# Column vectors of the gated graph layer computed by rows, with new instruction sequences on all engines

## The edit

The stage g_c now takes the small weight (4 columns of its high and 4 of its low part) as the stationary side and both halves of x as the moving side, which gives rows of 8x256. ScalarE copies them to SBUF, and a new stage g_c_t multiplies them with an 8x4 selection matrix, which adds the high and low rows and turns them into columns. VectorE adds the bias as before. All four lists of stages are new; the list of TensorE is shown, those of the others are left out.

```diff
@@ -49,51 +49,51 @@
 
 ORDER = {
     "PE": [
-        ("g_ha_3_1", 1), ("g_ha_3_0", 1), ("d_k", 2), ("g_ha_t", 1), ("a_x_t", 0), ("g_gate_x", 1), ("d_q", 2),
-        ("g_gate", 1), ("d_scores_0", 2), ("d_v", 2), ("a_k", 0), ("d_scores_1", 2), ("a_q", 0), ("a_v", 0),
-        ("a_scores_0", 0), ("d_probs_0", 2), ("d_probs_1", 2), ("d_probs_2", 2), ("d_probs_3", 2), ("a_scores_1", 0),
-        ("d_values_0", 2), ("b_x_t", 1), ("a_probs_0", 0), ("a_probs_1", 0), ("d_values_1", 2), ("a_probs_2", 0),
-        ("a_probs_3", 0), ("a_values_0", 0), ("a_values_1", 0), ("d_out", 2), ("a_out", 0), ("b_m", 1), ("b_sem", 1),
-        ("g_adj_t", 0), ("b_q", 1), ("g_x_t", 0), ("b_k", 1), ("g_z_0", 0), ("b_unit_t", 1), ("g_c", 0),
-        ("b_scores_0", 1), ("g_wh_0", 0), ("g_z_1", 0), ("g_s_0", 0), ("b_cos_0", 1), ("g_wh_1", 0), ("g_s_1", 0),
-        ("b_transpose_0", 1), ("b_transpose_1", 1), ("b_transpose_2", 1), ("b_transpose_3", 1), ("g_wh_2", 0),
-        ("b_values_0", 1), ("g_z_2", 0), ("b_scores_1", 1), ("g_p_0", 0), ("g_s_2", 0), ("g_z_3", 0), ("b_cos_1", 1),
-        ("g_p_1", 0), ("b_transpose_4", 1), ("g_wh_3", 0), ("b_transpose_5", 1), ("b_transpose_6", 1), ("g_s_3", 0),
-        ("b_transpose_7", 1), ("g_p_2", 0), ("b_values_1", 1), ("g_hf", 0), ("b_out", 1), ("g_ha_0_1", 0),
-        ("g_ha_0_0", 0), ("g_ha_1_1", 0), ("g_ha_1_0", 0), ("g_p_3", 0), ("g_ha_2_0", 0), ("g_ha_2_1", 0),
-        ("d_x_t", 1),
+        ("b_transpose_6", 2), ("b_transpose_7", 2), ("g_p_3", 1), ("b_values_1", 2), ("g_ha_2_1", 1), ("g_ha_3_1", 1),
+        ("b_out", 2), ("g_ha_2_0", 1), ("g_ha_3_0", 1), ("g_hf", 1), ("g_ha_t", 1), ("g_gate_x", 1), ("a_x_t", 0),
+        ("d_x_t", 2), ("g_gate", 1), ("d_q", 2), ("d_k", 2), ("d_v", 2), ("d_scores_0", 2), ("d_scores_1", 2),
+        ("a_v", 0), ("a_k", 0), ("a_q", 0), ("d_probs_0", 2), ("d_probs_1", 2), ("a_scores_0", 0), ("d_probs_2", 2),
+        ("a_scores_1", 0), ("d_probs_3", 2), ("d_values_0", 2), ("d_values_1", 2), ("a_probs_0", 0), ("a_probs_1", 0),
+        ("b_x_t", 1), ("a_probs_2", 0), ("a_probs_3", 0), ("a_values_0", 0), ("a_values_1", 0), ("d_out", 2),
+        ("a_out", 0), ("b_m", 1), ("b_q", 1), ("b_sem", 1), ("g_x_t", 0), ("g_adj_t", 0), ("b_k", 1), ("g_c", 0),
+        ("g_wh_0", 0), ("g_c_t", 0), ("g_z_0", 0), ("b_unit_t", 1), ("g_wh_1", 0), ("b_scores_0", 1), ("g_z_1", 0),
+        ("g_s_0", 0), ("g_wh_2", 0), ("b_cos_0", 1), ("g_z_2", 0), ("b_transpose_0", 1), ("g_s_1", 0), ("g_p_0", 0),
+        ("b_transpose_1", 1), ("b_transpose_2", 1), ("g_z_3", 0), ("b_transpose_3", 1), ("g_wh_3", 0),
+        ("b_values_0", 1), ("g_s_2", 0), ("b_scores_1", 1), ("g_s_3", 0), ("g_p_1", 0), ("g_ha_0_0", 0),
+        ("g_ha_0_1", 0), ("b_cos_1", 1), ("g_p_2", 0), ("g_ha_1_0", 0), ("b_transpose_4", 1), ("b_transpose_5", 1),
+        ("g_ha_1_1", 0),
     ],
...
@@ -586,7 +586,7 @@
         G.adj_bf_ready = signal("l1_adj_bf")
         G.wh_psum, G.wh_f = signal("l1_wh_psum", HG), signal("l1_wh_f", HG)
         G.wh_hi, G.wh_sb = signal("l1_wh_hi", HG), signal("l1_wh_sb", HG)
-        G.c_psum, G.c_sb = signal("l1_c_psum"), signal("l1_c_sb")
+        G.c_psum, G.c_sb = signal("l1_c_psum", 2), signal("l1_c_sb", 2)
         G.z_psum, G.z_hi, G.z_sb = signal("l1_z_psum", HG), signal("l1_z_hi", HG), signal("l1_z_sb", HG)
         G.s_psum, G.tanh = signal("l1_s_psum", HG), signal("l1_tanh", HG)
         G.a_f, G.a_hi, G.a = signal("l1_a_f", HG), signal("l1_a_hi", HG), signal("l1_a", HG)
@@ -615,7 +615,10 @@
         G.w_f, G.w_g, G.w_g2 = (split_sb(f"g_w_{n}", [P, T, DIM]) for n in ("f", "g", "g2"))
         G.b_wh, G.b_gate = sb("g_b_wh", [P, HG * DIM]), sb("g_b_gate", [P, DIM])
         G.b_z, G.b_c = sb("g_b_z", [P, T, HG]), sb("g_b_c", [P, HG])
-        G.w_c = split_sb("g_w_c", [P, T, HG])
+        G.w_c_rows = sb("g_w_c", [P, T, 2 * HG], F32R)
+        G.w_c = G.w_c_rows[:, :, 0:HG], G.w_c_rows[:, :, HG:2 * HG]
+        G.c_rows = plain(20)[0:2 * HG, 0, :]
+        C.sel = sb("sel", [2 * HG, HG])
 
 
         S = Names()
@@ -779,6 +782,7 @@
 
         def dve_setup(dve):
             done, halves = [0], [0]
+            dve.tensor_tensor(C.sel[:, :], C.ident[0:2 * HG, 0:HG], C.ident[0:2 * HG, HG:2 * HG], ALU.add)
 
             def source(n, width, inner):
                 src = banks[n % 8][:, 0:width]
@@ -966,11 +970,17 @@
 
             def g_c(g):
                 pe.wait_ge(G.x_t_sb.sem, G.x_t_sb.at(g))
+                for kc in range(T):
+                    for half in range(2):
+                        last = pe.matmul(BA[2][0:2 * HG, 0:NODES], G.w_c_rows[:, kc, :], G.xt[half][:, kc, :],
+                                         start=(kc == 0 and half == 0), stop=(kc == T - 1 and half == 1))
+                last.then_inc(G.c_psum.sem, 1)
+
+            def g_c_t(g):
+                pe.wait_ge(G.c_sb.sem, G.c_sb.at(g, 1))
                 for it in range(T):
-                    for kc in range(T):
-                        last = pe_product(pe, BA[2][:, it * HG:(it + 1) * HG],
-                                          part(G.xt, slice(None), kc, slice(it * P, (it + 1) * P)),
-                                          part(G.w_c, slice(None), kc), kc == 0, kc == T - 1)
+                    last = pe.matmul(BA[2][:, NODES + it * HG:NODES + (it + 1) * HG], G.c_rows[:, it * P:(it + 1) * P],
+                                     C.sel[:, :], start=True, stop=True)
                 last.then_inc(G.c_psum.sem, 1)
 
             def g_z(g, h):
@@ -982,7 +992,7 @@
             def g_s(g, h):
                 pe.wait_ge(G.z_sb.sem, G.z_sb.at(g, h + 1))
                 if h == 0:
-                    pe.wait_ge(G.c_sb.sem, G.c_sb.at(g))
+                    pe.wait_ge(G.c_sb.sem, G.c_sb.all(g))
                 else:
                     pe.wait_ge(G.tanh.sem, G.tanh.at(g, h))
                 pe_node_major(pe, BA[2], G.zt[h % 2], G.xt).then_inc(G.s_psum.sem, 1)
@@ -1058,6 +1068,8 @@
                     g_z(g, int(stage[4:]))
                 elif stage == "g_c":
                     g_c(g)
+                elif stage == "g_c_t":
+                    g_c_t(g)
                 elif stage.startswith("g_s_"):
                     g_s(g, int(stage[4:]))
                 elif stage.startswith("g_p_"):
@@ -1208,7 +1220,7 @@
             def g_s(g, h):
                 act.wait_ge(G.s_psum.sem, G.s_psum.at(g, h + 1))
                 if h == 0:
-                    act.wait_ge(G.c_sb.sem, G.c_sb.at(g))
+                    act.wait_ge(G.c_sb.sem, G.c_sb.all(g))
                 if h >= 2:
                     act.wait_ge(G.a.sem, G.a.at(g, h - 1))
                 elif later(g):
@@ -1248,6 +1260,11 @@
                     g_z(g, int(stage[4:]))
                 elif stage.startswith("g_s_"):
                     g_s(g, int(stage[4:]))
+                elif stage == "g_c":
+                    act.wait_ge(G.c_psum.sem, G.c_psum.at(g, 1))
+                    if later(g):
+                        act.wait_ge(G.ha_psum.sem, G.ha_psum.all(g - 1))
+                    act.activation(G.c_rows, BA[2][0:2 * HG, 0:NODES], ACT.Copy).then_inc(G.c_sb.sem, 1)
                 elif stage.startswith("g_a_"):
                     g_a(g, int(stage[4:]))
                 elif stage.startswith("g_p_"):
@@ -1377,12 +1394,13 @@
                     g_wh(g, int(stage[5:]))
                 elif stage.startswith("g_z_"):
                     g_z(g, int(stage[4:]))
-                elif stage == "g_c":
-                    dve.wait_ge(G.c_psum.sem, G.c_psum.at(g))
+                elif stage == "g_c_t":
+                    dve.wait_ge(G.c_psum.sem, G.c_psum.all(g))
                     if later(g):
                         dve.wait_ge(G.tanh.sem, G.tanh.all(g - 1))
                     for it in range(T):
-                        last = dve.tensor_tensor(G.c[:, it, :], BA[2][:, it * HG:(it + 1) * HG], G.b_c[:, :], ALU.add)
+                        last = dve.tensor_tensor(G.c[:, it, :], BA[2][:, NODES + it * HG:NODES + (it + 1) * HG], G.b_c[:, :],
+                                                 ALU.add)
                     last.then_inc(G.c_sb.sem, 1)
                 elif stage.startswith("g_a_"):
                     g_a(g, int(stage[4:]))
```

More of the change, by code:

```diff
@@ L65 @@
     ],
     "ACT": [
[L67 to L71, removed]
[4 rows of a table removed]
+        ("a_x_t", 1), ("d_x_t", 3), ("g_gate", 2), ("d_q", 3), ("d_k", 3), ("d_exps_0", 3), ("d_exps_1", 3),
@@ L76 @@
+        ("d_exps_2", 3), ("d_exps_3", 3), ("a_k", 1), ("a_q", 1), ("d_probs_0", 3), ("d_probs_2", 3), ("a_exps_0", 1),
+        ("a_exps_1", 1), ("a_exps_2", 1), ("a_exps_3", 1), ("a_probs_0", 1), ("a_probs_2", 1), ("a_o_copy", 1),
+        ("b_x_t", 2), ("g_x_t", 1), ("b_k", 2), ("g_c", 1), ("b_q", 2), ("g_z_0", 1), ("b_unit_t", 2), ("g_wh_0", 1),
[5 rows of a table added]
     ],
     "DVE": [
-        ("b_factors", 2), ("b_copy_5", 2), ("b_copy_7", 2), ("g_p_2", 1), ("g_a_3", 1), ("b_scale", 2), ("b_sum", 2),
```

(16 more changed lines are left out.)

## The program it belongs to

```python
x = layernorm(x + L0(x, adj))   # a: attention, 4 heads
x = layernorm(x + L1(x, adj))   # g
x = layernorm(x + L2(x, adj))   # b
x = layernorm(x + L3(x, adj))   # d: attention, 4 heads

def L1(h, adj, W, bW, attn, A_w, fc_w, g1_w, g2_w, gbias):
    Wh = einsum('bni,hoi->bhno', h, W) + bW[None, :, None, :]
    e = einsum('bhno,hop->bhnp', Wh, attn)
    scores = einsum('bhnp,bhmp->bhnm', e, Wh)
    A_mat = tanh(where(adj[:, None, :, :], scores, 0.0))
    hp = relu(einsum('bhnm,bhmo->bhno', A_mat, Wh))
    cat = transpose(hp, (0, 2, 1, 3)).reshape(hp.shape[0], hp.shape[2], -1)
    ha = cat @ A_w.T
    hf = h @ fc_w.T
    coeff = sigmoid(hf @ g1_w.T + ha @ g2_w.T + gbias)
    return hf * coeff + ha * (1.0 - coeff)
```

## The kernel as it stood

| | |
|---|---|
| Time, median of 3 runs | 2783.31 us (2779.02 to 2783.71) |
| Profiled execution | 2784.76 us |
| Its span | 2782.9 us |
| TensorE (PE) busy | 2662.1 us, 96% |
| Weight loads (PEld) busy | 2332.1 us, 84% |
| VectorE (DVE) busy | 1972.8 us, 71% |
| ScalarE (ACT) busy | 1398.4 us, 50% |
| GpSimd (POOL) busy | 908.0 us, 33% |
| Chain of waits that ended last | TensorE 69%, VectorE 21%, issue 5%, ScalarE 3% |

### Profiler output for the unedited kernel

The page is one execution under the profiler, slowest core; times in us unless marked ns, Lnnn a source line. Parts: engine busy times, 40 slices in busy tenths (PEclk is TensorE's granted clock), DMA queues, the critical chain, the costliest instruction groups (busy, mean ns, idle before and its releaser), DMA issues.

```text
span 2782.9 us, 62595 instructions
## 1 busy us (share of the span) xinstructions
PE 2662.1 (96%) x21777; PEld 2332.1 (84%) x21777; DVE 1972.8 (71%) x6629; ACT 1398.4 (50%) x3861; POOL 908.0 (33%) x979
## 2 busy tenths in 40 slices
PE   8799999999999999999999999999999999999985
PEld 7788888888888888888898888888888889888873
DVE  2367777778777767777777777777877777777764
ACT  1355445555454545544555545554554554554542
POOL 1223233432323333323343233333332434332331
PEclk8899999999999999999999999999999999999996
DMA  4000000000000000000000000000000000000000
GB/s 128 6 3 11 1 11 10 9 9 9 0 9 9 9 9 9 9 0 9 9 9 9 9 0 9 9 9 9 9 4 6 9 9 9 9 9 0 10 5 8
DMA packets 44481, 29.77 MB, mean 11 GB/s; under 512 B 21264, under 2 KB 44048, under 8 KB 44432
## 3 DMA queue, kind: packets, MB, share of 16 engines
q1 hardware_dynamic: 44432, 29.13, 3.6%
HBM read 20.73 MB, written 8.39 MB: 10 GB/s over the span
## 4 chain that ended last, share of the span: by engine, by line
PE 69%; DVE 21%; issue 5%; ACT 3%; DVEq 1%; POOL 0%; DMA 0%; SPq 0%; ACTq 0%; POOLq 0%
PE bank L247 13%; PE bank L249 12%; PE bank L248 12%; PE bank L246 9%; PE bank L1139 4%; PE bank L324 4%; PE bank L236 4%; PE bank L313 3%; PE bank L1121 3%; DVE b L420 2%; DVE x L170 2%; PE bank L1149 2%; DVE arena L420 2%; DVE b L463 2%; DVE l_st L158 2%
## 5 line engine op out<-in xcount | busy, mean ns | idle before, releaser
L1533 POOL TENSOR_TENSOR arena_r<-a,arena_r 128x512 fp32r<-128x512 f32 x128 | 166.0, 1297 | 585.0 <-ACT arena_r L1229 585.0
L1279 ACT ACTIVATE b<-b,s_sh 128x256 f32<-128x256 f32 x512 | 253.7, 499 | 116.0 <-DVE s_sh L420 116.0
L178 POOL TENSOR_SCALAR l_ve<-l_mv 128x2 f32<-128x2 f32 x128 | 29.0, 227 | 864.2 <-DVE l_mv L163 861.8
L247 PE MATMUL bank<-arena_r 128*128 128x256 f32 x1024 | 301.4, 294 | 1.8 <-POOL arena_r L1538 1.8
L248 PE MATMUL bank<-arena_r 128*128 128x256 f32 x1024 | 289.8, 283 | 0.0
L249 PE MATMUL bank<-arena_r 128*128 128x256 f32 x1024 | 289.5, 283 | 0.0
L1538 POOL TENSOR_TENSOR arena_r<-a,arena_r 128x512 fp32r<-128x512 f32 x128 | 165.5, 1293 | 174.6 <-ACT arena_r L1223 172.1
L247 PEld LDWEIGHTS bank<-arena_r 128*128 128x128 f32 x1024 | 195.6, 191 | 22.5 <-issue 20.6
L420 DVE CUSTOM_DVE_ANT_0 b<-bank,s_add 128x256 f32<-128x256 f32 x512 | 183.4, 419 | 39.9 <-PE bank L1121 39.0
L1439 DVE SCALAR_TENSOR_TENSOR b<-bank,b 128x256 f32<-128x256 f32 x512 | 185.1, 416 | 20.3 <-PE bank L1130 20.0
L249 PEld LDWEIGHTS bank<-arena_r 128*128 128x128 f32 x1024 | 196.1, 191 | 0.0
(11 more groups left out here) (273 smaller groups left out, 9099.4 us busy)
## 6 DMA issues: line engine op xcount, KB each, us to landing
x_in<-in_x SPq DMA_DIRECT2D x32, 256.0 KB, 2.8
out<-x SPq DMA_DIRECT2D x32, 256.0 KB, 2.1
adj_a<-in_adj SPq DMA_DIRECT2D x32, 64.0 KB, 2.5
adj_b<-in_adj SPq DMA_DIRECT2D x32, 64.0 KB, 2.4
a<-in_L_gnn_W SPq DMA_DIRECT2D x4, 256.0 KB, 3.3
b<-in_L_gnn_A_w SPq DMA_DIRECT2D x1, 1024.0 KB, 7.1
arena<-in_L_gnn_attn SPq DMA_DIRECT2D x4, 256.0 KB, 7.2
g_b_wh<-in_L_gnn_bW SPq DMA_DIRECT2D x1, 512.0 KB, 9.2
```

The source lines that it names most:

```text
L247: pe.matmul(out, w[0], x[0], start=first, stop=False)
L1279: last = act.activation(S.e[:, n, it, :], S.e[:, n, it, :], ACT.Exp, bias=S.sh[:, it, h:h + 1], scale=-1.0, accum_out=S.sums[:, it, h:h + 1])
L1533: pool.tensor_tensor(G.wh[h % 2][1], G.whf[:, h % 2, :, :], G.wh[h % 2][0].bitcast(F32), ALU.subtract).then_inc(G.wh_sb.sem, 1)
```

## Measured

New time over old: 0.9714, so faster.

The kernel after takes 2702.41 us (median of 4 runs, 2695.89 to 2706.63), the kernel before 2783.51 us beside it. The ratio is 0.9714, 95% interval 0.9689 to 0.9739: 81 us, or 2.9%, faster, four and a half times the 18 us of the forecast and outside its range.

The account below looks back on a forecast made before the run. The prediction took TensorE to bound the steady loop. From 2783 us it took off 20 us for the new products and added 2 us for the new order, giving 2765 us, range 2738 to 2796 us.

Parts of the forecast that it names:

- What bounds the kernel: Steady loop: TensorE bounds it, busy 587.2 of 600 us, with gaps of about 1.8 us for each graph.
- the term for the new order: Whole loop, stages reordered: TensorE's waits stay near their old sum, a loss of 2 us.
- The largest wait that the prediction named: Attention transposes waiting for the normalised probabilities: 21.7 us in 34 waits; waits as a whole expected near their old sum.
- The product: Column vectors on TensorE: 1.41 us of narrow products becomes 0.78 us, gaining 0.6 us a graph, 20 us in all.
- All of it lies on TensorE's path: New column-vector products: the whole net gain of 0.6 us for each graph, 20 us, falls on TensorE's path.
- The other side: Layer d's transposes: shorter cover, TensorE waits about 1 us more a graph for VectorE's masks, near 2797 us; slower given 0.20.

## Looking back

### Why the prediction was wrong

**The main cause.** The new order of the stages brings three quarters of the gain. With the new lists and the old product the kernel took 2721.7 us against 2782.2 us; with the new product and the old lists, 2790.5 us. In the traces a pass of the loop falls by 2.66 us, and 1.89 us of that are waits of TensorE that are gone (3.06 us before, 1.17 us after, by the starts of the matmuls). Some 0.5 us more come from two changes of tile shape fewer in a pass (an estimate from the starts).

**What bounds the kernel** was right: TensorE. Its visible gaps were read as 1.8 us a graph, 57 us in 32 graphs, and measured 1.76 us; the starts of the matmuls put the waits at 3.06 us, 98 us in all. A matmul is shown with 0.28 us and the next starts 0.12 us later, so a short wait lies under the shown end of the last one. Of the wait ahead of g_x_t (0.39 us a pass) the profile's list of waits has 7.2 us in 20 entries, of that ahead of g_z_0 (0.31 us) none that repeats once a graph. A TensorE that is 98% busy (587.2 of 600 us) here still had waits of 3.7% of a pass (3.06 of 82.40 us).

**The step that failed** is the term for the new order, "I expect the waits to stay near their old sum: a loss of 2 us". The order measured a gain of some 61 us. The term rested mainly on one comparison, that the work of TensorE between layer d's first scores and its first transpose shrinks from 8.2 to 5.4 us. By the starts it shrinks from 9.05 to 5.69 us, so that much is so. But it counts only one side. Whether TensorE waits there depends as much on what VectorE has to do in between. Before, the gate's g_mix, g_sum, g_stats and g_norm_out stood among the masks; after, only g_norm_out does, and the others run while TensorE computes d_q, d_k and d_v. With those stages put back among the masks on VectorE alone, and TensorE's list untouched, the kernel took 2763.3 instead of 2702.4 us, with 1.18 us more wait a pass ahead of that very transpose. The largest wait that the prediction named, for layer a's probabilities, fell from 21.7 to 13.1 us in total, against "stay near".

**What the prediction left out** are layers g and b. Three waits there, ahead of g_x_t, g_z_0 and b_transpose_4, made 1.25 us a pass and are gone in the new order. The profile's list of waits before has the last of them once for each graph (first row below) and the first only in part of the graphs (second row), both smaller than by the starts (total us, times, longest):

```profile
PE bank L1139 <- DVE b L1439: 11.8, 32, 0.9
...
PE bank L236 <- DVE a L170: 7.2, 20, 3.7
```

**The product** was forecast at 0.6 us a graph, 20 us. In the new order it is worth 19.3 us. That is near the forecast, but in part by luck. The stage itself saves 0.41 us (1.41 to 1.00 us): the four wide products cost 0.47 us as said (0.48), the return to columns 0.53 us instead of 0.3 us. The two fp32 products are four matmuls in the trace, and each loads a full-width stationary side, 8x128, in 186 ns, against 88 ns for the 128x8 of the wide products and 192 ns for the 128x128 of the old ones. The Trainium skill, page "TensorE: Matmul & The Clock Gate", section "LDWEIGHTS (loading the stationary operand)", says that the load goes by the columns of the stationary operand and not by its rows; these three durations agree, though 8 columns still take almost half of what 128 take. The other 0.2 us a pass go with a wait of 0.29 us ahead of b_unit_t that the old product has in the new order.

**"All of it lies on TensorE's path"** was wrong as a general claim. In the old order the same product made the kernel 0.3% slower (ratio 1.0029, interval 1.0019 to 1.0040): the scores of layer b then waited 0.61 us for ScalarE's copy, which the slow stage had covered before. Time saved on the engine that bounds is a gain only if what comes next is ready.

**The other side**, 1 us more wait a graph ahead of layer d's transposes, did not happen: there was no wait ahead of d_probs_0 after.

**How the 1.89 us of waits divide** is read from the traces and was not confirmed by a kernel that got a part of the gain: 1.25 us in layers g and b, 1.06 us in the attention core, less 0.42 us of new waits at its edges. The three partial orders ended at 2825 to 2834 us, each slower than both whole ones, by waits at the seams: with three moves in layers g and b, 1.13 us ahead of b_unit_t; with the old core in the new kernel, 1.1 and 1.72 us; with the new core in the old kernel, 2.35 us. The first and the last of these also lost 0.9 and 1.0 us a pass to a lower granted clock. Apart from these, the waits of the core and of layers g and b were about those of the order that each had, with two of the three old ones in g and b gone by the three moves and the third up from 0.31 to 0.70 us.

### What to carry to other kernels

Where one engine bounds and its matmuls overlap in the record, take its waits from the starts of its instructions, stage by stage, and not from the idle share; that is what a new order can win from, and it was 1.7 times the visible sum here. Judge a list of stages with the lists of the other engines beside it: four stages moved on VectorE alone cost 61 us, and each of three half-way orders was slower than both ends. A cheaper product pays where its consumer and the next stage are ready, so try it again in each order.

### What the runs showed of the hardware that was not expected

Waits can cost twice. In the kernel before with three moves (a_norm_out and d_norm_out earlier, g_adj_t later) TensorE was idle for 0.42 and 0.92 us within 3 us, up to 1336.09 us, and then its granted clock fell. Stretches of that kernel, granted clock third from the end:

```profile
1331.00:1337.90 6.90, 5.56 (x48) 5.14 (x46) 4.55 (x12) 3.61 (x8) 4.40 (x4) 1.00 0.00 0
1337.90:1341.20 3.30, 3.30 (x23) 2.49 (x23) 1.81 (x9) 0.12 (x1) 0.00 (x0) 0.50 0.26 83
1341.30:1421.00 79.70, 77.22 (x640) 67.93 (x639) 58.13 (x197) 42.70 (x119) 28.24 (x30) 1.00 0.02 5
1421.00:1424.60 3.60, 3.60 (x35) 3.02 (x34) 1.94 (x9) 0.60 (x1) 0.12 (x1) 0.81 0.01 2
```

For 3.3 us TensorE had 0.50, the lower level of 1.2 GHz, and the sixteen score matmuls in it took 2.09 us instead of the 1.15 us of the same stage before. Such stretches return every one or two passes in this kernel and in the one with the new core in the old kernel; both have a mean clock of 0.973, the kernel before 0.982. What one costs can be read off: with the three moves a pass without it takes 82.96 us and one with it 84.52 us (10 of 18 passes), with the new core 83.22 and 84.69 us (12 of 18). So it costs about 1.5 us each time, 0.9 and 1.0 us a pass in the mean. Without it a pass with the three moves is 0.56 us longer than before, and its waits are up by 0.58 us. Not every wait does it: the kernel with the old core in the new one waits 1.72 us at one place in each pass, and its mean clock is 0.981. What decides between them is left open.

A change of tile shape on TensorE costs about as much as one of the waits that went. After the score matmuls of 32 rows, from the start of the last one to the second matmul of the next split product it is 0.53 us, where it is 0.23 us between two split products (means of the trace before). The Trainium skill, page "TensorEngine Tiling (Array Packing)", section "Key Properties", says that switching the tiling mode drains TensorE; these gaps agree. The other changes away from scores or values, to full 128x128 blocks, cost 0.25 to 0.30 us more than one without a change of shape. The old order makes 13 of them in a pass and the new one 11, since it runs d_scores_0 and 1, and d_values_0 and 1, behind each other. Two fewer are some 0.55 us a pass (an estimate from these gaps), about a fifth of the gain.
